# Maxima of the attention scores: unmasked tiles of two heads over 64 partitions each, in the two halves of the array

## The chip, the cores and the metric

One Trainium2 chip, all 8 cores, one launch. Four sequences of 1024 tokens are split two cores to a sequence: a core takes every second token of its sequence as queries (512 rows) and all 1024 as keys. No core waits for another. The metric is device microseconds of the slowest core. Engines are named as in the profile: PE (matrix products; PEld is its weight load), DVE (vector), ACT (scalar), POOL, and SP, which issues DMAs.

## The reference

A transformer layer: layer norm, causal attention with 16 heads of 64, projection, layer norm and residual, then a gated feed-forward net. What matters here is the middle:

```python
q = jnp.einsum('bsd,hed->bhse', x, wq)
k = jnp.einsum('bsd,hed->bhse', x, wk)
scores = jnp.einsum('bhse,bhte->bhst', q, k) / scale
scores = jnp.where(causal_mask, NEG, scores)
weights = jax.nn.softmax(scores, axis=-1)
heads = jnp.einsum('bhst,bhte->bhse', weights, v)
```

## The kernel before

Numbers are carried as pairs of f16, a high part and a low part. Two heads make a pair, u = 0 to 7, since 128 partitions hold 64 values of each of two heads: `k_hi`, `k_lo`, `q_hi`, `q_lo` have the even head in partitions 0 to 63 and the odd head in 64 to 127, two buffers by the parity of u. From these, SP's DMAs build stacked operands for every head: `ks_all` (64 rows of high part over 64 of low part, and a second copy of the high part over mask rows) and `qs_all` (the query's high part twice, and versions with mask rows below).

Every head h goes through these steps:

1. Scores for the maxima (`max_scores`, items "s"). Queries lie on the output's partitions. 4 blocks of 128 queries, 8 tiles of 128 keys, and only tiles up to the diagonal: 2560 columns, packed into 5 banks of 512 (`MAX_BANKS`). Tiles wholly below the diagonal ("full") use k[:, 0] in long products at L691; the two diagonal tiles of a block use the mask rows, one product of 128 columns each at L693. All of these run over 128 partitions. `s_ps` has 2 banks, taken in turn; bank n waits until bank n-2 has been reduced (`max_done` of n-1).
2. DVE's maximum of every bank (`row_max`, L1085), and four small operations that join the parts into `neg_max` (L1095, L1100).
3. A product that turns the maxima to a row (item "m", L627), which ACT (L907) and DVE (L1045) copy into the mask rows of the query operand.
4. Scores with the keys on the partitions (`scores`, items "st", L719, L721, L722), five slots j = 0 to 4 per head; ACT takes the exponential twice (L924 in f32, L927 in f16); POOL, late DVE, makes the low part (L1322, L1109).
5. Products with the values (`values`, items "pv", L751, L752, L755), one head later; DVE divides (L1117, L1121).

Beside it run the products that make k, q, v of later pairs (L581 to L591), the transposes and projection of finished pairs (L575, L800 to L803), with ACT and DVE writing high and low parts (L912, L1062).

The order of all engines comes from one hand-written list. `START` and `START_DVE` cover heads 0 and 1's maxima and head 0's slots. Then `schedule()` goes through slots n = 5h + j. At every slot it places st(h, j); then up to two banks of maxima, as long as the number c of banks placed is below n + 1 + `S_LEAD`, 8 before; then k, q, v or projection work from `beside()`; then "m" of the head that begins two slots later; then pv(h-1, j-1). PE and DVE walk the same list, each strictly in order; for DVE "s" is the reduction, "m" the copy, "misc" the low part, and pv(h, 3) the division.

For the start this means: banks (2,0) and (2,1) at n = 5, (2,2) and (2,3) at n = 6, (2,4) and (3,0) at n = 7, (3,1) and then m(2) at n = 8, (3,2) at n = 9, st(2,0) at n = 10.

Of the kernel before, what the change touches and what calls it, by code (L numbers as in the profile page):

```python
# [85 lines left out]
assert NM == NS  # L86

MAX_ORDER = [3, 2, 0, 1]

# [31 lines left out]
V_BUFS, V_HEADS = 2, 4  # L121
S_LEAD = 8
M_LEAD = 2


def misc_items(*tasks):
# [9 lines left out]
    + [("st", 0, 1), ("s", 1, 2)] + misc_items(("v", 0, 1)) + [("st", 0, 2), ("s", 1, 3)] + misc_items(("v", 0, 0))  # L136
    + [("st", 0, 3), ("s", 1, 4)] + misc_items(("v", 0, 2), ("m", 1, 0)) + [("st", 0, 4)] + misc_items(("v", 0, 3))
)
# [6 lines left out]
    + misc_items(("kd", 1, 0), ("kd", 1, 1), ("qd", 1, 0))  # L145
    + [("st", 0, j) for j in range(NS)]
)
# [76 lines left out]
def build(nc, xk, xo, wq, wk, wv, wo, wg, wu, wd, ident_in, aux_q, aux_k, key_cols, key_ones, out):  # L224
# [11 lines left out]
    with ctx:  # L236
# [37 lines left out]
        p_lo = sb("p_lo", [P, 2, CHUNKS_P, GROUP], F16)  # L274
        part_max = sb("part_max", [P, 2, 6], F32)
        neg_max = sb("neg_max", [P, 2, 2, P], F16)
# [54 lines left out]
        def o_blocks(h, i0, i1):  # L331
# [37 lines left out]
            sem(n) for n in ("misc_filled", "misc_hi", "misc_lo", "m_by_dve"))  # L369
        s_ready, max_done, neg_max_made = (  # L370
            sem(n) for n in ("s_ready", "max_done", "neg_max_made"))
        st_ready, exp_done = sem("st_ready"), sem("exp_done")
# [197 lines left out]
        def _(pe):  # L570
# [92 lines left out]
            def max_scores(h, c):  # L663

                n = h * NM + c
                if n >= 2:
                    pe.wait_ge(max_done, n - 1)
                b, k, q = (h // 2) % K_BUFS, ks[(h // 2) % K_BUFS][h % 2], qs[(h // 2) % K_BUFS][h % 2]
                if h < 2 and c in (0, FIRST_DIAGONAL):
# [4 lines left out]
                    else:  # L674
                        pe.wait_ge(misc_lo, lo_count(misc_at("kd", 0, key_half)))
                if c == 0:
                    if h >= 2:
                        pe.wait_ge(k_stacked[b][h % 2], stackings(h // 2) * 32)
                        pe.wait_ge(q_stacked[b][h % 2], stackings(h // 2) * 32)
                for i, t0, tiles, at in MAX_BANKS[c][0]:  # L680
                    rows = slice(i * P, (i + 1) * P)
# [4 lines left out]
                    if h == 1 and c == FIRST_DIAGONAL:  # L686
                        pe.wait_ge(copied_in, 32)
                    if h < 2 * K_BUFS and c == FIRST_DIAGONAL:
# [123 lines left out]
            for item in ITEMS:  # L812
                if item[0] == "misc":
                    misc(*item[1:])
                elif item[0] == "s":
                    max_scores(*item[1:])
                elif item[0] == "st":
                    scores(*item[1:])
# [57 lines left out]
        def _(act):  # L876
# [25 lines left out]
            def misc(kind, u, half):  # L902
                n = misc_at(kind, u, half)
                act.wait_ge(misc_filled, n + 1)
                if kind == "m":
# [86 lines left out]
        def _(dve):  # L992
# [84 lines left out]
            def row_max(h, c):  # L1077

                n = h * NM + c
                parts, cols = MAX_BANKS[c]  # L1080
                dve.wait_ge(s_ready, n + 1)
                if c == 0 and h >= 2:
# [3 lines left out]
                                        s_ps[:, n % 2, 0:len(parts) * keys].rearrange("p (i k) -> p i k", k=keys),  # L1086
                                        AX_X, ALU.max, negate=True).then_inc(max_done, 1)
                if c == NM - 2 and h == 0:
                    dve.wait_ge(maxima_cleared, 1)
                if c == NM - 2 and h >= 2:  # L1090
                    dve.wait_ge(misc_filled, misc_at("m", h - 2, 0) + 1)
                if c >= NM - 2:
                    k = c - (NM - 2)
                    dve.wait_ge(max_done, n)
                    ts(neg_max_at(h, k), part_max[:, h % 2, 2 + k:3 + k], part_max[:, h % 2, k:k + 1],  # L1095
                       1.0 / MAX_UNIT, ALU.min, ALU.mult)
                if c == NM - 1:
                    dve.wait_ge(max_done, n + 1)
                    for i in range(2, 4):
                        last = ts(neg_max_at(h, i), part_max[:, h % 2, 2 + i:3 + i],  # L1100
                                  part_max[:, h % 2, 2 + i:3 + i], 1.0 / MAX_UNIT, ALU.min, ALU.mult)
                    last.then_inc(neg_max_made, 1)

            def split(h, j):
# [32 lines left out]
            for item in ITEMS_DVE:  # L1137
# [6 lines left out]
                elif item[0] == "s":  # L1144
                    row_max(*item[1:])
                elif item[0] == "copy_k":
                    copy_k(item[1])
# [305 lines left out]
```

## Time and profile before

| | us |
|---|---|
| median of 2 runs | 159.81 (158.37 and 161.24) |
| the profiled execution, time | 159.05 |
| its span on the slowest core (core 2) | 157.3 |
| spans of all cores | 155.6 to 157.3 |
| PE busy | 142.4 (91%) |
| DVE busy | 134.9 (86%) |
| ACT busy | 123.3 (78%) |
| POOL busy | 114.9 (73%) |

The span leaves 1.75 us of the profiled execution's time around it. Busy PE counts the whole record of a product, while records overlap in the pipeline: what the array pays for a product in a stream is the distance from its start to the next one's start, which the chain that ended last shows.

### The profile page before, as it was taken

The numbers are of one execution on the slowest core, as the hardware profiler recorded it, in microseconds if no ns is written. First come the engines' busy times: TensorE is split into PE (matmuls) and PEld (weight loads), VectorE is DVE, ScalarE is ACT, GpSimd is POOL, SyncE is SP. The second block draws the span as 40 slices with busy tenths as digits, with TensorE's granted clock in tenths as the row PEclk, the third lists the DMA queues.
The fourth block names the chain that finished last, engine by engine and source line by source line (L and its number), as shares of the span: only waits on it lengthen the run. The fifth ranks groups of instructions, "written<-read, shape, count | busy, mean of one in ns | idle before, by whom it ended". The sixth has DMA issues, their size and how long they took to land.

```text
span 157.3 us, 5332 instructions; the slowest of 8 cores (155.6 to 157.3 us)
## 1 busy us (share of the span) xinstructions
PE 142.4 (91%) x1971; PEld 104.9 (67%) x1971; DVE 134.9 (86%) x362; ACT 123.3 (78%) x267; POOL 114.9 (73%) x167
## 2 busy tenths in 40 slices
PE   7999868899998999999999989999999999996940
PEld 2343446478867886886788768878877888752720
DVE  3788978998989898999889798979899966979883
ACT  3158769888988979996999799979988999532751
POOL 0568979899969997998799899968777963014162
PEclk9999999999999999999999999999999999999995
DMA  6799856798709752960393069006900000000001
GB/s 132 164 199 214 258 111 144 158 233 206 203 13 218 160 140 47 213 156 27 83 219 74 4 144 211 19 0 153 202 25 0 4 4 0 4 0 0 6 0 67
DMA packets 12426, 16.57 MB, mean 105 GB/s; under 512 B 1712, under 2 KB 7984, under 8 KB 12400
## 3 DMA queue, kind: packets, MB, share of 16 engines
q1 hardware_dynamic: 12256, 16.16, 44.6%
q8 instruction: 16, 0.26, 0.7%
q14 instruction: 10, 0.08, 0.2%
q10 hardware_dynamic: 144, 0.07, 0.1%
HBM read 5.60 MB, written 0.26 MB: 37 GB/s over the span
## 4 chain that ended last, share of the span: by engine, by line
PE 56%; DVE 17%; ACT 9%; DMA 7%; issue 6%; POOL 2%; POOLq 0%; DVEq 0%; SPq 0%; ACTq 0%
PE st_ps L719 8%; PE st_ps L721 6%; PE s_ps L691 5%; PE o_ps L755 4%; PE o_ps L751 4%; PE o_ps L752 4%; DVE part_max L1085 3%; DMA qs_all<-qs_all 3%; DMA x_sb<-xk 3%; PE s_ps L693 3%; ACT p_hi L927 3%; PE misc_ps L588 2%; PE misc_ps L591 2%; PE misc_ps L589 2%; PE st_ps L722 2%
## 5 line engine op out<-in xcount | busy, mean ns | idle before, releaser
L1322 POOL TENSOR_TENSOR p_lo<-p_f,p_hi 128x448 f16<-128x448 f32 (+1 forms) x73 | 77.1, 1075 | 11.5 <-ACT p_hi L927 11.3
L1085 DVE TENSOR_REDUCE part_max<-s_ps 128x1 f32<-128x512 f32 (+1 forms) x80 | 53.9, 683 | 2.0 <-PE s_ps L693 1.3
L924 ACT ACTIVATE p_f<-st_ps 128x448 f32<-128x448 f32 (+1 forms) x80 | 46.6, 582 | 8.6 <-PE st_ps L722 8.2
L927 ACT ACTIVATE p_hi<-st_ps 128x448 f16<-128x448 f32 (+1 forms) x80 | 47.0, 587 | 0.0
L719 PE MATMUL st_ps<-qs_all,ks_all 128*128 128x512 f16 (+7 forms) x128 | 32.9, 285 | 1.4 <-DVE qs_all L1045 0.7
L752 PE MATMUL o_ps<-v_ext,p_hi 128*128 128x64 f16 x300 | 33.0, 193 | 0.0
L751 PE MATMUL o_ps<-v_ext,p_hi 128*128 128x65 f16 x300 | 32.9, 192 | 0.0
L755 PE MATMUL o_ps<-v_ext,p_lo 128*128 128x65 f16 x300 | 29.9, 194 | 0.0
L721 PE MATMUL st_ps<-qs_all,ks_all 65*128 65x448 f16 (+6 forms) x112 | 29.1, 273 | 0.0
L751 PEld LDWEIGHTS o_ps<-v_ext,p_hi 128*128 128x128 f16 x300 | 27.8, 98 | 1.6
L752 PEld LDWEIGHTS o_ps<-v_ext,p_hi 128*128 128x128 f16 x300 | 26.1, 97 | 2.4
L755 PEld LDWEIGHTS o_ps<-v_ext,p_lo 128*128 128x128 f16 x300 | 24.0, 97 | 0.0
L722 PE MATMUL st_ps<-qs_all,ks_all 128*128 128x64 f16 x128 | 23.5, 193 | 0.0
L691 PE MATMUL s_ps<-ks_all,qs_all 128*128 128x512 f16 (+1 forms) x64 | 20.5, 325 | 2.3 <-DMA qs_all<-qs_all 1.5
L722 PEld LDWEIGHTS st_ps<-qs_all,ks_all 128*128 128x128 f16 x128 | 12.6, 98 | 5.2
L693 PE MATMUL s_ps<-ks_all,qs_all 128*128 128x128 f16 x128 | 14.9, 218 | 0.4 <-DVE part_max L1085 0.4
L719 PEld LDWEIGHTS st_ps<-qs_all,ks_all 128*128 128x128 f16 x128 | 11.9, 97 | 3.8 <-issue 1.5
L1282 POOL TENSOR_TENSOR rstd<-veps,minus_half 128x2 f32<-128x2 f32 (+1 forms) x6 | 4.8, 808 | 13.1 <-DVE veps L1010 12.0
L1062 DVE SCALAR_TENSOR_TENSOR k_lo<-misc_ps,k_hi 128x512 f16<-128x512 f32 x13 | 9.0, 689 | 3.4 <-ACT k_hi L912 3.4
L693 PEld LDWEIGHTS s_ps<-ks_all,qs_all 128*128 128x128 f16 x128 | 10.0, 97 | 2.5 <-DVE part_max L1085 0.7
L721 PEld LDWEIGHTS st_ps<-qs_all,ks_all 65*128 65x128 f16 x112 | 10.8, 97 | 0.9
L1062 DVE SCALAR_TENSOR_TENSOR v_ext<-misc_ps,v_ext 128x512 f16<-128x512 f32 x13 | 8.9, 686 | 2.8 <-ACT v_ext L912 2.8
(220 smaller groups left out, 336.5 us busy)
## 6 DMA issues: line engine op xcount, KB each, us to landing
ks_all<-k_hi SPq DMA_DIRECT2D x14, 256.0 KB, 3.4
qs_all<-q_hi SPq DMA_DIRECT2D x14, 192.0 KB, 3.3
ks_all<-k_lo SPq DMA_DIRECT2D x14, 128.0 KB, 3.1
qs_all<-aux_q SPq DMA_DIRECT2D x3, 384.0 KB, 6.0
qs_all<-q_hi SPq DMA_DIRECT2D x14, 64.0 KB, 3.0
qs_all<-q_lo SPq DMA_DIRECT2D x14, 64.0 KB, 2.5
ks_all<-aux_k SPq DMA_DIRECT2D x3, 256.0 KB, 7.6
x_sb<-xk SPq DMA_DIRECT2D x2, 256.0 KB, 4.0
```

The costliest lines, as they stand in the source:

```text
L691: last = mm(o[:, 0:full * P], q[:, 0, rows], k[:, 0, t0 * P:(t0 + full) * P], start=True, stop=True)
L693: last = mm(o[:, (t - t0) * P:(t - t0 + 1) * P], q[:, 1 + t % 2, rows], k[:, 1, t * P:(t + 1) * P], start=True, stop=True)
L719: mm(o, k[:, 0, key], q[:, 0, q0:ROWS], start=True, stop=False)
L721: mm(o[:, GROUP:], k[0:HEAD + 1, 1, key], q[0:HEAD + 1, 3, q1:ROWS], start=False, stop=False)
L722: last = mm(o[:, 0:GROUP], k[:, 1, key], q[:, 3, q0:q1], start=False, stop=True)
L751: mm(o, chunk(p_hi, t), value(t)[:, HEAD:2 * HEAD + 1], start=start, stop=False)
L752: mm(o[:, 0:HEAD], chunk(p_hi, t), value(t)[:, 0:HEAD], start=False, stop=False)
L755: return mm(o, chunk(p_lo, t), value(t)[:, HEAD:2 * HEAD + 1], start=False, stop=stop)
L924: nc.scalar.activation(p_f[:, j, 0:SLOT_WIDTH[j]], scored, ACT.Exp)
L927: nc.scalar.activation(slot_part(p_hi, h, j), scored, ACT.Exp).then_inc(exp_done, 1)
L1085: nc.vector.tensor_reduce(part_max[:, h % 2, cols], s_ps[:, n % 2, 0:len(parts) * keys].rearrange("p (i k) -> p i k", k=keys), AX_X, ALU.m ...
L1322: gp.tensor_tensor(slot_part(p_lo, h, j), p_f[:, j, 0:SLOT_WIDTH[j]], slot_part(p_hi, h, j), ALU.subtract).then_inc(lo_done["pool"], 1)
```

## The change

For heads 2 to 15 the banks are packed anew: the first `FULL` = 3 banks of a head hold only full tiles, the last two only diagonal tiles. The full banks of the two heads of a pair are made together (item "sp"): for every product of the even head over partitions 0 to 63 there follows one of the odd head over partitions 64 to 127, straight from `q_hi` and `k_hi`, into the other bank of `s_ps`. Such a pair of banks waits until both banks of `s_ps` have been reduced. The diagonal banks stay single, over 128 partitions, from the stacked operands; they are the first that wait for the stacking DMAs. Heads 0 and 1 are as before. DVE reduces the two banks of an "sp" one after the other, and has five small operations a head, not four, to join the parts. `S_LEAD` goes from 8 to 11, and the first "sp" stands at the end of `START`. A wait of ACT keeps a later k or q from overwriting the high parts before the products have read them.

```diff
+PAIR_BANKS = [
+    ([(3, 0, 4, 0)], slice(0, 1)),
+    ([(2, 0, 4, 0)], slice(1, 2)),
+    ([(3, 4, 2, 0), (1, 0, 2, 256)], slice(2, 4)),
+    ([(3, 6, 2, 0), (2, 4, 2, 256)], slice(4, 6)),
+    ([(1, 2, 2, 0), (0, 0, 2, 256)], slice(6, 8)),
+]
+FULL = 3
+def bank_number(h, c):
+    if h < 2:
+        return h * NM + c
+    return h // 2 * 2 * NM + (2 * c + h % 2 if c < FULL else 2 * FULL + h % 2 * (NM - FULL) + c - FULL)
-S_LEAD = 8
+S_LEAD = 11
...
-    + [("st", 0, 3), ("s", 1, 4)] + misc_items(("v", 0, 2), ("m", 1, 0)) + [("st", 0, 4)] + misc_items(("v", 0, 3))
+    + [("st", 0, 3), ("s", 1, 4)] + misc_items(("v", 0, 2), ("m", 1, 0)) + [("st", 0, 4), ("sp", 1, 0)]
+    + misc_items(("v", 0, 3))
...
-    + [("st", 0, j) for j in range(NS)]
+    + [("sp", 1, 0)] + [("st", 0, j) for j in range(NS)]
...
-    items, c = list(START), 2 * NM
+    banks = []
+    for u in range(1, PAIRS):
+        banks += [("sp", u, f) for f in range(FULL)] + [("s", h, f) for h in (2 * u, 2 * u + 1) for f in range(FULL, NM)]
+    items, c = list(START), 2 * NM + 2
+    banks.pop(0)
...
-        for _ in range(2):
-            if c < min(n + 1 + S_LEAD, HEADS * NM):
-                items.append(("s", *divmod(c, NM)))
-                c += 1
+        room = 2
+        while room and banks and c < n + 1 + S_LEAD:
+            items.append(banks.pop(0))
+            step = 2 if items[-1][0] == "sp" else 1
+            c, room = c + step, room - step
...
-                if c == 0:
-                    if h >= 2:
-                        pe.wait_ge(k_stacked[b][h % 2], stackings(h // 2) * 32)
-                        pe.wait_ge(q_stacked[b][h % 2], stackings(h // 2) * 32)
-                for i, t0, tiles, at in MAX_BANKS[c][0]:
+                if h >= 2 and c == FULL:
+                    pe.wait_ge(k_stacked[b][h % 2], stackings(h // 2) * 32)
+                    pe.wait_ge(q_stacked[b][h % 2], stackings(h // 2) * 32)
...
+                for i, t0, tiles, at in (PAIR_BANKS if h >= 2 else MAX_BANKS)[c][0]:
...
+            def pair_scores(u, c):
+                n = bank_number(2 * u, c)
+                pe.wait_ge(max_done, n)
+                if c == 0:
+                    pe.wait_ge(misc_hi, misc_at("q", u, 0) + 1)
+                last = [None, None]
+                for i, t0, tiles, at in PAIR_BANKS[c][0]:
+                    for e in range(2):
+                        rows = slice(e * HEAD, (e + 1) * HEAD)
+                        last[e] = mm(s_ps[:, (n + e) % 2, at:at + tiles * P], q_hi[rows, u % 2, i * P:(i + 1) * P],
+                                     k_hi[rows, u % 2, t0 * P:(t0 + tiles) * P], start=True, stop=True)
+                for e in range(2):
+                    last[e].then_inc(s_ready, 1)
...
+                if kind in ("k", "q") and u >= 3:
+                    act.wait_ge(s_ready, bank_number(2 * (u - 2) + 1, FULL - 1) + 1)
...
+            def pair_joins(h, c):
+                n = bank_number(h, c)
+                if c == FULL:
+                    dve.wait_ge(max_done, n)
+                    ts(part_max[:, h % 2, 0:1], part_max[:, h % 2, 2:3], part_max[:, h % 2, 0:1], None, ALU.min
+                       ).then_inc(max_joined, 1)
+                    dve.wait_ge(misc_filled, misc_at("m", h - 2, 0) + 1)
+                if c == NM - 1:
+                    dve.wait_ge(max_done, n)
+                    join(h, 1, 5, 1)
+                    dve.wait_ge(max_joined, h - 1)
+                    join(h, 0, 4, 0)
+                    dve.wait_ge(max_done, n + 1)
+                    join(h, 3, 6, 3)
+                    join(h, 2, 7, 7).then_inc(neg_max_made, 1)
...
+                elif item[0] == "sp":
+                    for h in (2 * item[1], 2 * item[1] + 1):
+                        row_max(h, item[2])
```

## Rows read from the trace of the kernel before

**Rows 1.** Spans and granted clocks of the cores: the slowest, and one other.

```profile
core 2: 157.3 us, clock 0.985
core 6: 155.6 us, clock 0.986
```

**Rows 2.** Busy time by stretch: start, then periods of ten slots; columns in the first line.

```profile
core 2: us, PE busy (x) PEld busy (x) DVE busy (x) ACT busy (x) POOL busy (x), PEclk, DMA share, GB/s
24.00:36.40 12.40, 11.25 (x145) 8.05 (x142) 11.82 (x27) 11.13 (x24) 11.28 (x20) 1.00 0.80 180
36.40:50.40 14.00, 13.49 (x216) 10.61 (x217) 12.89 (x31) 12.92 (x29) 12.22 (x17) 1.00 0.62 153
50.40:65.00 14.60, 14.60 (x232) 11.81 (x233) 13.06 (x31) 12.92 (x29) 13.03 (x22) 1.00 0.58 134
...
80.00:95.30 15.30, 14.70 (x233) 11.72 (x232) 13.67 (x32) 14.24 (x32) 14.12 (x22) 1.00 0.48 109
...
109.90:125.00 15.10, 14.52 (x242) 11.88 (x241) 14.22 (x42) 13.67 (x31) 11.82 (x13) 1.00 0.27 62
```

**Rows 3.** Pieces of the chain that ended last: start, time paid, what.

```profile
53.70 0.22 PE s_ps L691
...
80.49 0.03 PE st_ps L722
```

**Rows 4.** Groups of instructions by shape, whole run: busy us, mean ns of one.

```profile
L1085 DVE TENSOR_REDUCE part_max<-s_ps 128x1 f32<-128x512 f32 x64 | 43.1, 683 | 1.9 <-PE s_ps L693 1.3
L752 PE MATMUL o_ps<-v_ext,p_hi 128*128 128x64 f16 x300 | 33.0, 193 | 0.0
L691 PE MATMUL s_ps<-ks_all,qs_all 128*128 128x512 f16 x32 | 11.8, 378 | 0.0
```

**Rows 5.** DVE in order of time before st(2,0): start, length, instruction.

```profile
29.23 1.28 DVE L1085 TENSOR_REDUCE part_max<-s_ps 128x1 f32<-128x512 f32 x2
30.42 0.68 DVE L1062 SCALAR_TENSOR_TENSOR k_lo<-misc_ps,k_hi 128x512 f16<-128x512 f32 x1
...
33.53 0.21 DVE L1095 TENSOR_SCALAR neg_max<-part_max 128x1 f16<-128x1 f32 x1
33.65 0.33 DVE L1100 TENSOR_SCALAR neg_max<-part_max 128x1 f16<-128x1 f32 x2
33.90 0.68 DVE L1085 TENSOR_REDUCE part_max<-s_ps 128x1 f32<-128x512 f32 x1
34.50 0.68 DVE L1062 SCALAR_TENSOR_TENSOR q_lo<-misc_ps,q_hi 128x512 f16<-128x512 f32 x1
35.09 0.68 DVE L1085 TENSOR_REDUCE part_max<-s_ps 128x1 f32<-128x512 f32 x1
35.81 0.42 DVE L1045 CAST qs_all<-misc_ps 1x256 f16<-1x256 f32 x1
36.26 0.69 DVE L1085 TENSOR_REDUCE part_max<-s_ps 128x1 f32<-128x512 f32 x1
```

**Rows 6.** The chain that ended last, at st(2,0) and at a bank that waited.

```profile
36.48 0.38 PE st_ps L719
...
93.31 0.69 DVE part_max L1085
94.00 0.05 issue
94.05 0.28 PE s_ps L691
```

**Rows 7.** PE in order of time, two successive banks of head 9.

```profile
77.63 0.38 PE L691 MATMUL s_ps<-ks_all,qs_all 128*128 128x512 f16 x1
...
78.90 0.27 PE L691 MATMUL s_ps<-ks_all,qs_all 128*128 128x256 f16 x1
```

**Rows 8.** DVE in order of time, beside the same two banks.

```profile
77.94 1.28 DVE L1085 TENSOR_REDUCE part_max<-s_ps 128x1 f32<-128x512 f32 x2
79.25 0.42 DVE L1045 CAST qs_all<-misc_ps 1x256 f16<-1x256 f32 x1
```

**Rows 9.** PE in order of time, a product over 65 partitions between two over 128.

```profile
79.92 0.38 PE L719 MATMUL st_ps<-qs_all,ks_all 128*128 128x512 f16 x1
...
80.14 0.35 PE L721 MATMUL st_ps<-qs_all,ks_all 65*128 65x448 f16 x1
...
80.33 0.19 PE L722 MATMUL st_ps<-qs_all,ks_all 128*128 128x64 f16 x1
```

More of the change, by code:

```diff
@@ L86 @@
 assert NM == NS
+PAIR_BANKS = [
[6 more added lines that the diff above has]
+FULL = 3
+assert len(PAIR_BANKS) == NM
+def bank_number(h, c):
+    if h < 2:
+        return h * NM + c
+    return h // 2 * 2 * NM + (2 * c + h % 2 if c < FULL else 2 * FULL + h % 2 * (NM - FULL) + c - FULL)
 MAX_ORDER = [3, 2, 0, 1]
@@ L274, in build @@
         p_lo = sb("p_lo", [P, 2, CHUNKS_P, GROUP], F16)
-        part_max = sb("part_max", [P, 2, 6], F32)
+        part_max = sb("part_max", [P, 2, 8], F32)
         neg_max = sb("neg_max", [P, 2, 2, P], F16)
@@ L369, in build @@
             sem(n) for n in ("misc_filled", "misc_hi", "misc_lo", "m_by_dve"))
-        s_ready, max_done, neg_max_made = (
-            sem(n) for n in ("s_ready", "max_done", "neg_max_made"))
+        s_ready, max_done, max_joined, neg_max_made = (
+            sem(n) for n in ("s_ready", "max_done", "max_joined", "neg_max_made"))
         st_ready, exp_done = sem("st_ready"), sem("exp_done")
@@ L663, in max_scores @@
             def max_scores(h, c):
-                n = h * NM + c
+                n = bank_number(h, c)
                 if n >= 2:
@@ L675, in max_scores @@
                         pe.wait_ge(misc_lo, lo_count(misc_at("kd", 0, key_half)))
-                if c == 0:
-                    if h >= 2:
-                        pe.wait_ge(k_stacked[b][h % 2], stackings(h // 2) * 32)
-                        pe.wait_ge(q_stacked[b][h % 2], stackings(h // 2) * 32)
-                for i, t0, tiles, at in MAX_BANKS[c][0]:
+                if h >= 2 and c == FULL:
+                    pe.wait_ge(k_stacked[b][h % 2], stackings(h // 2) * 32)
+                    pe.wait_ge(q_stacked[b][h % 2], stackings(h // 2) * 32)
+                    if h < 2 * K_BUFS:
+                        pe.wait_ge(spare_in[b], 32)
+                for i, t0, tiles, at in (PAIR_BANKS if h >= 2 else MAX_BANKS)[c][0]:
                     rows = slice(i * P, (i + 1) * P)
@@ L687, in max_scores @@
                         pe.wait_ge(copied_in, 32)
-                    if h < 2 * K_BUFS and c == FIRST_DIAGONAL:
+                    if h < 2 and c == FIRST_DIAGONAL:
                         pe.wait_ge(spare_in[b], 32)
@@ L816, in _ @@
                     max_scores(*item[1:])
+                elif item[0] == "sp":
+                    pair_scores(*item[1:])
                 elif item[0] == "st":
@@ L1077, in row_max @@
             def row_max(h, c):
-                n = h * NM + c
-                parts, cols = MAX_BANKS[c]
+                n = bank_number(h, c)
+                parts, cols = (PAIR_BANKS if h >= 2 else MAX_BANKS)[c]
                 dve.wait_ge(s_ready, n + 1)
@@ L1087, in row_max, with join, first_joins @@
                                         AX_X, ALU.max, negate=True).then_inc(max_done, 1)
+            def join(h, to, a, b):
+                part = [part_max[:, h % 2, i:i + 1] for i in (a, b)]
+                return ts(neg_max_at(h, to), part[0], part[1], 1.0 / MAX_UNIT, ALU.min, ALU.mult)
+            def first_joins(h, c):
+                n = bank_number(h, c)
                 if c == NM - 2 and h == 0:
                     dve.wait_ge(maxima_cleared, 1)
-                if c == NM - 2 and h >= 2:
-                    dve.wait_ge(misc_filled, misc_at("m", h - 2, 0) + 1)
                 if c >= NM - 2:
@@ L1094, in row_max @@
                     dve.wait_ge(max_done, n)
-                    ts(neg_max_at(h, k), part_max[:, h % 2, 2 + k:3 + k], part_max[:, h % 2, k:k + 1],
-                       1.0 / MAX_UNIT, ALU.min, ALU.mult)
+                    join(h, k, 2 + k, k)
                 if c == NM - 1:
@@ L1099, in row_max @@
                     for i in range(2, 4):
-                        last = ts(neg_max_at(h, i), part_max[:, h % 2, 2 + i:3 + i],
-                                  part_max[:, h % 2, 2 + i:3 + i], 1.0 / MAX_UNIT, ALU.min, ALU.mult)
+                        last = join(h, i, 2 + i, 2 + i)
                     last.then_inc(neg_max_made, 1)
+            def pair_joins(h, c):
+                n = bank_number(h, c)
+                if c == FULL:
[11 more added lines that the diff above has]
+                    join(h, 2, 7, 7).then_inc(neg_max_made, 1)
             def split(h, j):
@@ L1145, in _ @@
                     row_max(*item[1:])
+                    (pair_joins if item[1] >= 2 else first_joins)(*item[1:])
+                elif item[0] == "sp":
+                    for h in (2 * item[1], 2 * item[1] + 1):
+                        row_max(h, item[2])
                 elif item[0] == "copy_k":
```

## The prediction

> **What bounds the kernel now.** I read the spans of the cores first: they lie within 1.7 us of each other at one clock, so core 2 stands for all [rows 1]. The sum below is made against its execution, 159.05 us (span 157.3 and 1.75 around it); the median of the two runs shown, 159.81, is 0.76 above.
>
> Then busy time by stretch. From the first slot of head 2 (36.4 us) to 125 us there are six periods of ten slots, 14.0 to 15.3 us each. PE is busy in all 14.60 us of the second, and idle for 0.6 us at most in any; its clock is granted in full (1.00, the 2.4 GHz level). DVE is busy 13.06 of the same 14.60 us, ACT 12.92, POOL 13.03 [rows 2]. So PE sets the pace there, but three engines follow at about 90%: a gain on PE is cut off after about 1 us in a period. In the stretch before, 24 to 36.4 us, DVE has only 0.58 us without work, PE 1.15 [rows 2]. There both are the bound.
>
> What a column costs is read from the chain that ended last: 0.22 us for 512 columns, 0.03 for 64 [rows 3], though the records are 0.378 and 0.193 us [rows 4]. The difference, 0.16 us in both, is the way through the array, and lies under later products.
>
> **What the change saves on PE.** A pair still issues 2 x 2560 columns. Of these 2 x 1536 are in full banks (512, 512, 256 + 256) and run two by two, if the halves work side by side: 1536 columns a pair are no longer paid, 3 x 0.216 = 0.65 us. Seven pairs: **-4.5 us**. The counts of products and weight loads stay 24 a pair.
>
> **The start, +3.1 us.** With a lead of 11, the ten slots' list puts sp(1,0) into the start, sp(1,1) at n = 5, sp(1,2) at 6, both diagonal banks of head 2 at 7, both of head 3 at 8, and only then m(2). DVE walks this order: ten reductions stand before its copy for m(2), where seven did. In the trace DVE goes without a gap from 29.23 to this copy at 35.81, and st(2,0) begins at 36.48, after it [rows 5, 6]. A reduction is paid with 0.60 us (29.23 to 30.42 for two), a join with 0.12 (33.53 to 33.65) [rows 5]. So: three reductions 1.8; six more joins 0.7 (five each for heads 2 and 3 against four for head 2); and sp(1,1) can be filled only after both reductions of sp(1,0), with nothing else for DVE to do: 0.05 from a reduction's end to the products [rows 6], 0.38 for the products [rows 4], 0.04 back, and the 0.08 by which reductions otherwise overlap, 0.55 us. Sum 3.05. PE's own work before st(2,0) doesn't shrink: eight banks' time (1.7 us) before, four pairs and four singles after. What is late is st(2,0), and behind it ACT, POOL and pv(1,0), which waits for DVE's division of head 0. DVE has three reductions less to do later, but later it is not the bound. Bounds: 1.8 (reductions alone) to 3.5 (the division too is behind one more reduction).
>
> **The wait for both banks, +2.25 us.** Before, a bank waited for the reduction two banks back. An sp waits for the last one too. sp(u,1) and sp(u,2) stand two slots behind the bank before, and I cost them at nothing: the low part or the copy lies between, and slots are 1.45 us. But sp(u,0) stands one slot behind the last diagonal bank, in the third and fourth slot of an odd head. The trace shows that place: the bank at 77.63 is reduced up to 79.22, PE is ready for the next at 78.90 [rows 7, 8]. That is 0.32 us of stall and 0.05 of handing over; the fifth join adds 0.12. I take 0.45 us. Behind it in PE's queue are pv(·,3) and the next head's st, so ACT waits too. Five pairs (u = 3 to 7; sp(2,0) falls into the start): 2.25. Bounds: 1.5 (0.3 each) to 3.5 (0.7 each).
>
> **Changing the shape, +2.0 us.** After st(2,0) there are 17 sp, each entered from products over 128 partitions and left to them: 34 changes. No row has one. Nearest is a product over 65 partitions between two over 128: 448 columns from 80.14 to 80.33, 0.19 us, which is its columns alone [rows 9]; by this a change is free. The other end is a full drain, 0.193 - 0.03 = 0.16 us, with a weight load that can't go ahead, 0.03: 0.19 [rows 4]. I take 0.06, near the free end, since a load that can't go ahead costs 0.03 and a part of the drain seems likely. Bounds 0 to 6.5.
>
> The Trainium skill, "TensorEngine Tiling (Array Packing)", section Tiling Modes, says that a change of tiling mode, not just of the tile, drains the engine. That speaks against this change. By the page, with the drain at the dear end, the sum would be 166.3 us; by the row, with free changes, 159.9.
>
> **At nothing.** The fifth join of a head after the start: twelve of 0.12 us, hidden by DVE's 1.5 us of idle time in a period of PE's [rows 2], and paid if DVE is the bound (1.4). The wait for the stacking DMAs three slots later: hidden already, for PE's idle time in these periods is under 0.6 us [rows 2]; SP's queue and its transfers don't change. ACT's new wait looks back 11 slots. The reductions keep 512 elements each.
>
> **The sum.** 159.05 - 4.5 + 3.1 + 2.25 + 2.0 = **161.9 us**, 1.8% over the profiled execution and 1.3% over the median. Own range 160 to 164.
>
> **Rivals.**
>
> *The drain is paid in full.* Place: both edges of each sp. 0.19 in place of 0.06 for 34 changes: +4.4, so 166.3. For it: products over 128 partitions before and after would find an empty array. Against it: [rows 9]. It decides above 0.12 us a change, where the sum passes 164. This is what the rule of the skill's page named above amounts to.
>
> *The halves don't run side by side.* Then nothing is saved: 161.9 + 4.5 = 166.4. For it: no row has two products at once; the chain pays one after the other [rows 3]. Against it: the two have different partitions and different banks of s_ps, so nothing in the program orders them.
>
> *PE alone sets the time.* The start isn't delayed and the new waits don't bite, since the lead of three more banks lets DVE catch up: 159.05 - 4.5 + 2.0 = 156.5, and 154.5 with free changes. For it: PE busy in the whole of a period, DVE with 1.5 us to spare [rows 2]. Against it: DVE's gapless stretch before st(2,0) [rows 5]. It decides where st(2,0) begins no later than 37.5 us.
>
> **How the numbers follow.** My forecast has 0.56, the full drain 0.13, halves in turn 0.09, PE alone 0.22. A measurement of this kernel can tell about 2%, some 3.2 us. Of the forecast's 0.56 I put 0.16 above 2%, the rest within, since 161.9 lies close to that bound. The two dear rivals are slower: together 0.38. Of PE alone 0.18 is faster by over 2%, 0.04 within. Within 2%: 0.40 + 0.04 = 0.44. The range 156 to 166.5 leaves out about half of PE alone and half of the dear rivals, some 0.2. With the unknown costs at their ends the sum runs from 159.05 - 4.5 + 1.8 + 1.5 + 0 = 157.9 to 159.05 - 4.5 + 3.5 + 3.5 + 6.5 = 168.1.
>
> **What would show it.** Saving: the two products of an sp start within a few hundredths of a microsecond of each other, and the chain pays 0.22 us for both. Start: the first L719 of head 2 near 39.5 us (its copy on DVE near 39), with ten reductions ahead. Wait: PE idle ahead of sp(u,0), released by L1085, about 0.45 us five times, and none ahead of the two others. Changes: from the last product before an sp to its first, and from its last to the next, the columns plus 0.06 us; 0.19 would be the full drain. Pace: periods of ten slots near 14.6 us, DVE above 92% in them. The forecast is wrong if the periods fall to 14.1 us or st(2,0) comes before 37.5 (then faster), or if an sp takes 0.4 us of array time (then slower).

## The result, and the profile after

| | before | after |
|---|---|---|
| median, us | 158.72 (10 runs) | 167.29 (11 runs) |
| ratio to before | | 1.053 [1.050, 1.056] |
| profiled execution, us | 159.05 | 165.98 |
| span of its slowest core | 157.3 | 164.2 |
| PE / DVE busy, us | 142.4 / 134.9 | 143.7 / 136.6 |

The change costs 5.3%. The forecast was 161.9 with a range to 166.5. Ratios and their intervals leave out runs in which some cores were slowed down, while the medians are over all runs.

The cores lie closer together than before [rows 1], so no single core is to blame. The rows after, answering to [rows 1]:

```profile
core 3: 164.2 us, clock 0.985
...
core 7: 163.6 us, clock 0.976
```

Where the time went is read from the starts of st(h,0), the first slot of a head, on the slowest core of either trace. st(2,0) goes from 36.48 to 39.91 (+3.43), st(12,0) from 109.78 to 115.74 (+5.96, so +2.53 in between), the end from 157.3 to 164.2 (+6.9, another +1.0 behind head 12). Every period of ten slots loses, and in one place. The stretch from st(odd,0) to st(even,0), called the odd half below, takes 7.18 us instead of 6.40 in most periods (from head 3 it takes 7.51 instead of 6.91, from head 9 7.88 instead of 7.27). The stretch from st(even,0) to st(odd,0), the even half, takes 7.90 instead of 8.10.

Busy time by stretch, kernel after, with the limits moved to the same slots as in [rows 2] (the start, three periods, the last; then two stretches of the start):

```profile
core 3: us, PE busy (x) PEld busy (x) DVE busy (x) ACT busy (x) POOL busy (x), PEclk, DMA share, GB/s
24.00:39.90 15.90, 12.18 (x139) 7.19 (x137) 13.94 (x35) 10.52 (x22) 11.53 (x20) 0.89 0.73 163
39.90:54.40 14.50, 13.54 (x220) 10.11 (x217) 12.78 (x33) 12.84 (x28) 12.01 (x16) 1.00 0.55 135
54.40:69.50 15.10, 14.62 (x235) 11.24 (x233) 13.12 (x33) 13.03 (x28) 13.29 (x23) 1.00 0.57 132
...
84.90:100.70 15.80, 14.61 (x235) 11.24 (x233) 13.83 (x34) 13.90 (x31) 14.07 (x23) 1.00 0.45 102
...
115.70:131.00 15.30, 13.61 (x234) 10.90 (x231) 13.83 (x40) 12.22 (x28) 10.79 (x12) 1.00 0.22 49
...
28.00:30.00 2.00, 0.48 (x2) 0.10 (x2) 1.46 (x3) 0.52 (x2) 1.85 (x5) 0.89 0.38 93
30.00:32.00 2.00, 2.00 (x7) 0.74 (x6) 1.29 (x2) 0.44 (x1) 1.39 (x4) 0.50 0.87 204
```

PE was busy in all of 14.60 us of the second period; now it is busy for 14.62 of 15.10, the same work with a gap. DVE's busy time hardly moves (13.06 to 13.12). The period is longer, yet no engine is busy for a larger share of it: work waits in turn. And near 30 us the granted clock is 0.50, the 1.2 GHz level, after a stretch in which PE was busy for a quarter of the time. In the kernel before, the granted clock is 1.00 on every core from 24 to 36 us.

DVE in order of time before st(2,0), kernel after, answering to [rows 5]:

```profile
28.18 1.28 DVE L1131 TENSOR_REDUCE part_max<-s_ps 128x1 f32<-128x512 f32 x2
30.16 1.29 DVE L1131 TENSOR_REDUCE part_max<-s_ps 128x1 f32<-128x512 f32 x2 [0.70 <-PE s_ps L734]
32.19 0.69 DVE L1108 SCALAR_TENSOR_TENSOR k_lo<-misc_ps,k_hi 128x512 f16<-128x512 f32 x1 [0.73 <-ACT k_hi L958]
...
38.64 0.57 DVE L1138 TENSOR_SCALAR neg_max<-part_max 128x1 f16<-128x1 f32 x4
39.24 0.41 DVE L1091 CAST qs_all<-misc_ps 1x256 f16<-1x256 f32 x1
```

Ten reductions stand before the copy, and DVE waits 0.70 us for sp(1,1) to be filled: PE and DVE take turns there, which the forecast had put at 0.55.

The waits of the kernel after, between 39.9 and 130 us:

```profile
PEld s_ps L734 <- DVE part_max L1131: 4.9, 7, 1.4
PE s_ps L734 <- DVE part_max L1131: 3.5, 5, 1.2
...
DVE k_lo L1108 <- ACT k_hi L958: 2.4, 5, 0.9
...
PE st_ps L761 <- DVE qs_all L1091: 1.2, 1, 1.2
```

PE waits five times at paired banks, always at sp(u,0), and once at st(13,0). A step further up, DVE's low part of k waits for ACT. That wait is not new, as rows of the kernel before show further down; new is what hangs on it.

PE in order of time, kernel after, at sp(5,0), and then at sp(5,1) (the bracket is the idle time before):

```profile
83.08 0.19 PE L764 MATMUL st_ps<-qs_all,ks_all 128*128 128x64 f16 x1
83.76 0.39 PE L734 MATMUL s_ps<-k_hi,q_hi 64*128 64x512 f16 x2 [0.49 <-DVE part_max L1131]
...
86.34 0.19 PE L764 MATMUL st_ps<-qs_all,ks_all 128*128 128x64 f16 x1
86.46 0.39 PE L734 MATMUL s_ps<-k_hi,q_hi 64*128 64x512 f16 x2
86.79 0.28 PE L607 MATMUL misc_ps<-w_hi,xT_hi 128*128 128x256 f16 x1
```

Two products of 512 columns are over in one record of 0.39 us: the halves work side by side. From 86.34, a product of 64 columns (0.03), the pair starts after 0.12, and after the pair the next product after 0.33 instead of 0.216. Each change of shape is about 0.10 us. At sp(5,0) PE stands from 83.11 to 83.76, 0.65 us. The change into the pair lies inside this wait and isn't paid on top: in f1_again below, which has no change of shape, PE stands 0.65 us at the same place.

The chain that ended last, kernel after, through the odd half of heads 7 to 8 (start, time paid, what):

```profile
77.88 0.21 PE st_ps L761
...
78.84 0.40 ACT p_hi L973
79.25 0.08 issue
79.32 0.11 ACT k_hi L958
79.44 0.58 issue
80.02 0.69 DVE k_lo L1108
80.71 0.60 DVE part_max L1131
...
81.79 0.49 DVE q_lo L1108
...
82.30 0.68 DVE part_max L1131
82.98 0.12 DVE part_max L1160
83.10 0.61 DVE part_max L1131
83.71 0.05 issue
83.76 0.39 PE s_ps L734 x2
...
84.98 0.28 PE st_ps L761
```

The chain leaves PE at st(7,0), goes through ACT's exponential and high part of k and DVE's low part of k, then through three reductions with joins and q's low part between them, and comes back to PE at sp(5,0) for the pv that the next slot stands behind. It takes 7.1 us from st to st, of which PE's columns are a small part.

Before, the chain in the odd halves from heads 5, 7 and 11 was PE alone. From heads 3 and 9 it already ran through ACT and DVE: the bank at 94.05 in [rows 6] is the end of such a stretch. DVE in order of time, kernel before, in the half from head 7, and then the chain in the half from head 9:

```profile
75.77 0.69 DVE L1062 SCALAR_TENSOR_TENSOR k_lo<-misc_ps,k_hi 128x512 f16<-128x512 f32 x1 [0.57 <-ACT k_hi L912]
...
89.15 0.40 ACT p_hi L927
...
89.63 0.62 ACT k_hi L912
...
90.27 0.69 DVE k_lo L1062
90.96 0.60 DVE part_max L1085
```

So k's low part waited for ACT before, too. In most periods that cost PE nothing, since a bank needed only the reduction two banks back.

### The profile page after: what moved, and what is told of

Its sections match the earlier page's. It is cut to its first block, busy times and chain, and to the rows that moved or that the text cites. A ratio compares the mean times of both kernels' runs of the same rounds, so it can differ in the third digit from the quotient of the medians.

```text
span 164.2 us, 5368 instructions; the slowest of 8 cores (163.6 to 164.2 us)
## 1 busy us (share of the span) xinstructions
PE 143.7 (88%) x1971; PEld 101.6 (62%) x1971; DVE 136.6 (83%) x376; ACT 123.5 (75%) x267; POOL 115.2 (70%) x167
## 4 chain that ended last, share of the span: by engine, by line
PE 38%; DVE 30%; ACT 15%; issue 10%; DMA 3%; POOL 2%; POOLq 0%; DVEq 0%; SPq 0%; ACTq 0%
DVE part_max L1131 11%; PE st_ps L761 5%; ACT p_hi L973 5%; PE s_ps L734 4%; PE st_ps L763 3%; PE o_ps L793 3%; DMA x_sb<-xk 3%; ACT p_f L970 3%; PE o_ps L797 3%; PE o_ps L794 3%; ACT v_ext L958 2%; DVE k_lo L1108 2%; PE misc_ps L614 2%; DVE q_lo L1108 2%; DVE neg_max L1138 1%
## 5 line engine op out<-in xcount | busy, mean ns | idle before, releaser
L1131 DVE TENSOR_REDUCE part_max<-s_ps 128x2 f32<-128x512 f32 (+1 forms) x80 | 52.6, 682 | 1.3 <-PE s_ps L734 0.7
L734 PE MATMUL s_ps<-k_hi,q_hi 64*128 64x512 f16 (+1 forms) x56 | 8.6, 347 | 6.4 <-DVE part_max L1131 6.3
L720 PE MATMUL s_ps<-ks_all,qs_all 128*128 128x128 f16 x128 | 12.5, 218 | 0.3 <-DVE part_max L1131 0.2
L958 ACT ACTIVATE k_hi<-misc_ps 128x512 f16<-128x512 f32 x13 | 7.8, 603 | 3.7 <-PE misc_ps L617 3.7
```

Source lines behind the costliest of these rows:

```text
L734: last[e] = mm(s_ps[:, (n + e) % 2, at:at + tiles * P], q_hi[rows, u % 2, i * P:(i + 1) * P], k_hi[rows, u % 2, t0 * P:(t0 + tiles) * P], ...
L1131: nc.vector.tensor_reduce(part_max[:, h % 2, cols], s_ps[:, n % 2, 0:len(parts) * keys].rearrange("p (i k) -> p i k", k=keys), AX_X, ALU.m ...
```

## Experiments

Half periods below are those of the middle core by span (before: st(2,0) at 35.35 us, odd half 6.40, even half 8.10, span 156.3; after: 39.43, 7.18, 7.90, span 163.7). "H4 to H12" is the time from st(4,0) to st(12,0), four periods: 59.40 before, 61.37 after. Before and after, the half periods of the eight cores agree to 0.03 us.

### What a change of shape costs: m1_shapes

84 products on zeros follow the kernel after, over 128, 64 and 65 partitions in turns; the time of the run holds them and is not compared.

```diff
+            for _ in range(6):
+                probe(0, ALL, CH)
+                probe(0, LOWER, CH)
+            for _ in range(6):
+                probe(0, LOWER, CH)
+                probe(1, UPPER, CH)
```

> The changed kernel with rows of zero products put at its end, before the last part: 512 columns over 128 partitions, over the lower 64, the two in turn, lower and upper 64 into two banks in turn, 128 and 65 in turn, and 64 columns over 128 and the lower 64 in turn. Theory A (a change of shape costs 0.10 us on either side, whatever the products): a turn of 128 and 64 takes 0.32 us per product where rows of one shape take 0.216; with 64 columns 0.13 in place of 0.03; lower and upper take 0.22 for both; 65 partitions cost nothing more. Theory B (the 0.10 us in the changed kernel is a weight load or a semaphore, not the shape): turns of 128 and 64 take 0.216. Theory C (a full drain): 0.16 us or more on either side, 0.38 per product.

The groups by shape, of the products of this probe:

```profile
L911 PE MATMUL st_ps<-zeros 128*128 128x512 f16 x20 | 6.5, 383 | 0.0
...
L911 PE MATMUL st_ps<-zeros 64*128 64x512 f16 x26 | 5.5, 379 | 0.0
L911 PE MATMUL st_ps<-zeros 65*128 65x512 f16 x6 | 2.3, 380 | 0.0
L911 PE MATMUL st_ps<-zeros 128*128 128x64 f16 x24 | 2.3, 196 | 0.0
```

The length of one product tells nothing of the shape. The distance of starts does (worked out from the records):

```
128 after 128, 512 columns             216 ns
64 after 64, same half                 216 ns
64 and 128 in turns, 512 columns       318 to 323 ns   (+104)
lower and upper half in turns          7 ns within a pair, 216 ns from pair to pair
65 and 128 in turns                    218 ns
128 after 128, 64 columns               29 ns
64 and 128 in turns, 64 columns        131 to 136 ns   (+104)
```

So a full bank made in pairs saves 0.216 us and costs 0.208 for its two changes. Per pair of heads: 3 x 0.216 - 6 x 0.104 = **0.03 us**. By this estimate the change has next to nothing to give, even where PE sets the pace.

### The changes taken away: f1_no_change, f1_again

Both run this edit: the even head's products go over all 128 partitions, the odd head's are cut to 64 columns, so a paired bank costs about the same columns with no change of shape.

```diff
-                        last[e] = mm(s_ps[:, (n + e) % 2, at:at + tiles * P], q_hi[rows, u % 2, i * P:(i + 1) * P],
-                                     k_hi[rows, u % 2, t0 * P:(t0 + tiles) * P], start=True, stop=True)
+                        cols = HEAD if e else tiles * P
+                        last[e] = mm(s_ps[:, (n + e) % 2, at:at + cols], q_hi[:, u % 2, i * P:(i + 1) * P],
+                                     k_hi[:, u % 2, t0 * P:t0 * P + cols], start=True, stop=True)
```

> The paired products run over all 128 partitions and the odd head's are cut to 64 columns, so the saving stays and no shape changes; the maxima of the full tiles are not the heads' own (the even bank sums both heads, the odd bank keeps older values), the work of all other engines and all waits stay. Theory A (0.10 us a change, 34 changes after the start, 0.03 to 0.06 us paid for the short products instead): 2 to 3 us faster than the changed kernel, about 164.7 us. Theory B (the waits for both banks and DVE set the pace, and a faster PE only waits longer): within 1 us of the changed kernel, 166.3 to 167.5.

> The kernel without changes of shape once more, for its profile: paired products over all 128 partitions, the odd head's cut to 64 columns; the even bank sums both heads and the odd bank keeps older values. Theory A (DVE's queue sets the pace in the odd head's slots): no 0.1 us gaps around the paired products, but longer waits in front of them, by about as much; time within 1 us of 167.3. Theory B (the changes of shape are paid): 2 to 3 us below the changed kernel.

Ratios 1.053 [1.044, 1.061] and 1.051 [1.016, 1.085], as the changed kernel. The half periods are read from the second run: 7.18 and 7.89. PE's gaps at sp(u,1) and sp(u,2) are gone, and nothing is gained. At sp(u,0) PE stands as long as in the changed kernel, and in the even half it now stands 0.27 us at the product of item m, which waits for DVE's low part of v. Its waits and weight-load waits, 42 to 116 us:

```profile
PE s_ps L734 <- DVE part_max L1131: 3.8, 6, 1.2
...
PEld misc_ps L653 <- DVE v_ext L1108: 1.2, 4, 0.3
```

In the odd half the changes don't lie on the path. In the even half PE does pay four of them, but a second path, through ACT's and DVE's parts of v, is about as long, so taking the changes away shortens neither half. The forecast's sum had added them as if PE alone counted.

### The wait moved: w1_late, l12_lead

w1_late puts sp(u,0) at the end of its slot, behind pv; l12_lead places all banks one slot earlier (`S_LEAD = 12`).

```diff
-            items.append(banks.pop(0))
+            bank = banks.pop(0)
+            (late if bank[0] == "sp" and bank[2] == 0 else items).append(bank)
...
+        items += late
```

> The first paired bank of each pair, sp(u,0), goes to the end of its slot, behind the products with the values, for PE and DVE alike. Theory A (PE stands still there 0.65 to 1.35 us because the last single bank is still being reduced): the stalls at the paired banks fall from 4.3 us to under 1 and the time by 2.5 to 4 us, to about 164. Theory B (DVE as a whole is behind, so PE waits for it somewhere else): the waits of PE move to another line and the time stays within 1 us of 167.3.

> A lead of 12 banks in place of 11: sp(u,0) comes a slot earlier, in the fourth slot of an odd head, which holds the copy of the maxima but not the division; the single banks come a slot earlier too. Theory A (the waits come from an uneven spread of DVE's work over the slots): the waits at the paired banks change place and sum, 2 to 4 us less of them, and the time falls by 1 to 3 us. Theory B (only the sum of DVE's work and the start count): within 1 us of 167.3, or slower by one more bank ahead of the start.

w1_late: 1.070 [1.060, 1.081], odd half still 7.18, even half 8.06. The wait goes from the bank to st(even,0), which stands behind the copy in the same DVE queue:

```profile
PE st_ps L763 <- DVE qs_all L1093: 3.9, 6, 0.7
```

l12_lead: 1.086 [1.073, 1.099], 7.43 and 8.31. Neither more room in PE's order nor more lead helps: the wait doesn't go away when sp(u,0) is placed elsewhere on PE.

### Less for DVE: d1_half, fd_both, j1_join

d1_half reduces only half the columns of each paired bank (its maxima are not the reference's); fd_both does this and has no changes of shape. j1_join moves the odd head's four joins behind the copy for m.

```diff
+                if h >= 2 and c < FULL:
+                    scored = scored[:, :, 0:keys // 2]
```

```diff
-                    (pair_joins if item[1] >= 2 else first_joins)(*item[1:])
+                    if item[1] >= 2 and item[1] % 2 and item[2] == NM - 1:
+                        held.append(item[1:])
+                    else:
+                        (pair_joins if item[1] >= 2 else first_joins)(*item[1:])
```

> The changed kernel, but DVE reduces only the first half of the columns of every paired bank (half of each part), so the maxima of the full tiles leave out half of the keys; 42 reductions fall from 0.60 to about 0.33 us, 11 us of DVE's work in all. Theory A (after the start DVE's queue is behind in the odd head's slots, and it is this queue and not PE's own time that makes PE wait): the waits at the paired banks nearly vanish, periods of ten slots fall from 15.4 to 14.5 us or below, and the time falls by 5 us or more, to 162 or below. Theory B (the changes of shape alone cost what is lost): the start gains 1 to 2 us and the periods stay above 15.1 us; 165 or above.

> Products without changes of shape and halved paired reductions together (maxima of the full tiles are not the heads' own: the even bank sums both heads, the odd bank keeps older values, and half of the keys are left out). Alone, neither moved the even heads' five slots (7.90 us each). Theory A (there PE with its changes and DVE with its reductions end together, so that one alone can't help): the even heads' slots fall to 7.4 to 7.7 us. Theory B (ACT or POOL sets them): they stay at 7.9.

> The four joins of the odd head, which stand on DVE between the last single reduction and the copy for the next head's m, go behind that copy; nothing else moves. Theory A (two chains end together at the first slot of an even head: the copy, and sp(u,0) with its wait for the last reduction): taking 0.5 us out of the one leaves the other, and the odd heads' five slots stay at 7.18 us. Theory B (the joins ahead of the copy alone are what the odd head lost): they fall to about 6.6 us.

d1_half: 1.034 [1.014, 1.054], yet both half periods are unchanged (7.18, 7.90); what it saves lies in the start and behind head 12. fd_both: 7.18 and 7.78, so the even half gives way a little only when the changes and the reductions go together. j1_join: 7.11. My theory that DVE's amount of work sets the period fell here. The odd half is the same 7.18 to the hundredth with half the paired reductions and without a change of shape. The chain shown above says why: no paired reduction is in it, all three reductions are those of diagonal banks, and of PE's work only what lies between sp(u,0) and the next st.

### Both ends at once: j1w1_both

Late sp(u,0) and late joins.

> The joins behind the copy, and sp(u,0) at the end of its slot. Theory A (both chains shortened at once): the odd heads' five slots fall from 7.18 us to 6.5 to 6.8, six times, and PE's time from one st(2u,0) to the next to 14.6 to 14.7 us; the start stays 3.4 us late; the spans of cores without a fallen clock are 2 to 3 us below those of the changed kernel (163.6), near 161. Theory B (PE and its changes of shape set the odd half): they stay above 7.0.

1.048 [1.024, 1.072]. The odd half falls to 6.69, and the even half grows to 8.5, since the bank that was put off makes sp(u,1) wait:

```profile
PE s_ps L736 <- DVE part_max L1133: 3.8, 7, 0.6
```

### The start: s1_start, c1_warm

s1_start leaves heads 2 and 3 in single banks with the lead of 8, and goes to 11 from slot 10 on. c1_warm issues eight products on zeros before sp(1,1).

```diff
+PAIRED = 4
-        while room and banks and c < n + 1 + S_LEAD:
+        while room and banks and c < n + 1 + (S_LEAD if n >= 2 * NS else 8):
```

```diff
+                    if item == ("sp", 1, 1):
...
+                        for _ in range(8):
+                            mm(misc_bank(free), zeros[:, 0:P], zeros[:, :], start=True, stop=True)
```

> Heads 2 and 3 are made in single banks as before, with the lead of 8 until the tenth slot, and 11 from there; pairs from u = 2 on. Theory A (ten reductions ahead of the copy for m(2) delay everything behind by 3.4 us): st(2,0) begins at 36.5 us, no clock falls near 30 us, and the time is 2.5 to 3.5 us below the changed kernel, about 164.3. Theory B (the three banks done early are given back later): st(2,0) at 36.5 us, but the next periods are longer and the time stays within 1 us of 167.3.

> The changed kernel with eight zero products of 512 columns in front of sp(1,1), into the bank that the next k product writes, where PE otherwise waits from about 27 to 29.5 us. Theory A (the wait near 29 us lets the clock fall to 1.2 GHz on the cores, and the core on which it falls longest sets the time): the clock stays granted in full on all or nearly all cores near 30 us, the spans draw closer, and the time is 1 to 3 us below the changed kernel, 164.5 to 166. Theory B (the fall lies beside DVE's queue and costs nothing): the clock stays, the time stays within 0.5 us of 167.3.

s1_start: 164.22 us, 1.037 [1.033, 1.041]; st(2,0) is back at 35.39, but heads 2 to 4 take 16.63 us instead of 14.47: about half of the gain is given back where the three banks of lead are made up. c1_warm: 1.042 [1.023, 1.061], which alone doesn't tell it from the changed kernel; the clock and the start do. Busy time by stretch, c1_warm, the same two microseconds as above, and no fall of the clock:

```profile
28.00:30.00 2.00, 1.54 (x8) 0.50 (x7) 1.52 (x4) 0.27 (x1) 1.85 (x4) 1.00 0.51 99
30.00:32.00 2.00, 1.76 (x12) 0.72 (x11) 1.90 (x4) 1.47 (x3) 1.14 (x5) 1.00 0.91 245
```

The granted clock is 1.00 there on all eight cores. st(2,0) is at 38.47 on the middle core (38.2 to 39.8 on the eight, against 39.3 to 39.9 in the changed kernel), so the start without a fall costs 3.12 us, and the fall adds 0.96.

### The loop broken: x1_order, x1_no_change

From the chain: only DVE's order is edited, in pairs u = 3 to 7. The low part of k goes behind the reduction of the even head's last bank, that of q behind the copy for m.

```diff
+for u in range(3, PAIRS):
+    for low, behind in ((("misc", "k", u, 1), ("s", 2 * u - 4 + 2, NM - 1)), (("misc", "q", u, 0), ("misc", "m", 2 * u - 2, 0))):
+        if ITEMS_DVE.index(low) < ITEMS_DVE.index(behind):
+            ITEMS_DVE.remove(low)
+            ITEMS_DVE.insert(ITEMS_DVE.index(behind) + 1, low)
```

> Only DVE's order is changed: in the odd half of a period the low part of k stands behind the reduction of the even head's last diagonal bank instead of ahead of it, and the low part of q behind the copy for m instead of ahead of two reductions. Theory A (the odd half is a loop: st(odd,0), ACT's exponentials, ACT's high part of k, DVE's low part of k, three reductions with the joins and the low part of q between them, sp(u,0), pv, st(even,0); PE's columns and the length of the paired reductions are not in it): the wait before sp(u,0) goes from 0.55 us to under 0.1, the odd half from 7.18 to about 6.6, the even half stays at 7.9, the time falls by some 3 us to 164.5. Theory B (mending one wait opens another of the same size, as in the run with late sp and joins): the odd half falls, the even half grows by as much, and the time stays within 1 us of 167.3.

> The same order of DVE, and no change of shape: of a paired bank the even head's products run over all 128 partitions and the odd head's make 64 columns only, so the maxima of those banks are not the reference's. Theory A: with the loop through DVE shortened PE's columns count again, so this run is 0.2 to 0.4 us a half period shorter than the one with the order alone (odd half 6.4, even half 7.5 to 7.7). Theory B: half periods as in the run with the order alone, since another loop holds them.

The odd half falls from 7.18 to 6.56, the even half goes from 7.90 to 8.03, H4 to H12 from 61.37 to 58.69: below the 59.40 of the kernel before. The ratio is 1.034 [1.022, 1.047], st(2,0) being as late as after. DVE in order of time in an odd half, and PE's waits, 42 to 125 us, on the same core:

```profile
77.86 0.20 DVE L1165 TENSOR_SCALAR part_max<-part_max 128x1 f32<-128x1 f32 x1
78.34 0.69 DVE L1136 TENSOR_REDUCE part_max<-s_ps 128x2 f32<-128x512 f32 x1 [0.28 <-PE s_ps L725]
78.95 0.57 DVE L1143 TENSOR_SCALAR neg_max<-part_max 128x1 f16<-128x1 f32 x4
79.43 0.68 DVE L1113 SCALAR_TENSOR_TENSOR k_lo<-misc_ps,k_hi 128x512 f16<-128x512 f32 x1
```

```profile
PE st_ps L766 <- DVE qs_all L1096: 1.2, 1, 1.2
PE s_ps L739 <- DVE part_max L1136: 0.6, 2, 0.4
```

DVE no longer waits for ACT there, PE's waits at paired banks fall from 3.5 to 0.6 us, and the even half grows by 0.13, not by 0.6. Theory A holds: the odd half was a loop from PE through ACT's and DVE's parts of k back to PE. With PE setting the pace again, the changes of shape count, if not in full: x1_no_change has 6.50 and 7.89, 0.2 us a period less, where six changes are 0.62 and its four short products cost some 0.12. What takes the rest was not tried.

The 0.71 us by which H4 to H12 beats the kernel before doesn't come from the paired banks where PE is the pace. In the two periods that PE paced before (14.50 us each) x1_order takes 14.60. It gains in the two whose chain already ran through ACT and DVE: from 15.04 to 14.62 and from 15.36 to 14.87. The new order was not run on the kernel before, so how much of this gain needs the paired banks at all stays open.

### What is left: s1_x1_order, best1, best2

best1 is s1_start with every sp late and the joins put off. s1_x1_order is s1_start with the new order. best2 has pairs from head 6 on only, a lead that grows from 8 to 11 by one in every five slots, the new order, and the copy for m of head 13 ahead of the last paired reductions:

```diff
+PAIRED = 6
+        while room and banks and c < n + 1 + min(S_LEAD, 8 + max(0, n - 7) // NS):
...
+ITEMS_DVE.remove(("misc", "m", HEADS - 3, 0))
+ITEMS_DVE.insert(ITEMS_DVE.index(("sp", PAIRS - 1, 2)), ("misc", "m", HEADS - 3, 0))
```

> A version from what was found: heads 2 and 3 in single banks as before, all paired banks at the end of their slots, the odd head's joins behind the copy. Theory A (start, odd half and the late copy at the end are three separate losses): st(2,0) near 36.4 us, odd heads' slots 6.5 to 6.8, the wait of 1.2 us before st(13,0) gone; 159.5 to 161.5 us, within 2% of the kernel before, and not faster than it, since a paired bank saves 0.216 us and two changes cost 0.208. Theory B (mending one opens another wait): 162 or above.

> Heads 2 and 3 in single banks with the short lead at the start, and the new order of DVE. Theory A: the two gains add up, 164.2 - 3 = 161, still above the kernel before, since a paired bank saves 0.216 us and its two changes cost 0.208. Theory B: 164, as without the order.

> All that was found, together: heads 2 to 5 in single banks, pairs from head 6 on; the lead of maxima grows from 8 to 11 by one in every five slots from slot 12 to 22; the new order of DVE; and DVE's copy for m of head 13 ahead of the reductions of the last paired bank. Theory A (the whole loss was DVE's and its order's: 3.4 us at the start or 2.3 where the lead is built in a burst, 0.6 in every odd half, 0.8 in the tail; the paired banks themselves are worth 3 x 0.216 - 6 x 0.104 = 0.03 us a pair): st(2,0) near 35.0, heads 2 to 4 within 0.5 us of before, no gap over 0.5 us before a paired bank, head 12 near 8.0, so 158.5, within 1% of before. Theory B (three more reductions have to be paid somewhere): 160 or more, ratio over 1.01, with the gaps moved into heads 3 to 6.

| | ratio to before | st(2,0) | head 2 to 4 | H4 to H12 | head 12 to 13 |
|---|---|---|---|---|---|
| before | | 35.35 | 13.90 | 59.40 | 8.02 |
| after | 1.053 [1.050, 1.056] | 39.43 | 14.47 | 61.37 | 8.83 |
| best1 | 1.028 [1.014, 1.042] | 36.12 | 16.58 | 61.21 | 7.68 |
| s1_x1_order | 1.015 [1.008, 1.023] | 35.01 | 16.17 | 58.68 | 8.83 |
| best2 | 1.014 [1.009, 1.018] | 35.12 | 15.19 | 60.04 | 7.64 |

In best2 head 4 takes 9.41 us instead of 8.10, and from st(2,0) to st(5,0) 2.60 us are lost (the middle core is the odd one here: on the other seven heads 2 to 4 take 14.84, head 4 takes 9.49, and 2.33 are lost). That is no less than where the lead was built in a burst (2.21 in s1_x1_order). So the lead that the paired banks need, three more reductions before PE can go on, was paid both ways. My theory that a slow build hides it fell with best2. No version reaches the kernel before.

## Why the forecast missed

Against the profiled execution it was 165.98 - 161.9 = 4.1 us short; the median is another 1.3 up. On the middle core the loss of 7.37 us of span is 4.08 to st(2,0), 0.57 in heads 2 to 4, 1.97 in H4 to H12, 0.75 behind it.

**The saving: mechanism right, counted too often.** Halves run side by side, 7 ns apart, at 216 ns a pair. But the 4.5 us are those of all 21 paired banks. Four of them stand before st(2,0), where the forecast itself has DVE as the bound and says that PE's work doesn't shrink; the 17 behind it are worth 3.7. The Trainium skill, "TensorE: Matmul & The Clock Gate", Part 3, says that products in different row groups run concurrently, started some 4 ns apart. The runs agree that they run at once, and measure 7 ns.

**The start: right, with a term left out.** +3.1 forecast, 3.12 without the fall of the clock, by the ten reductions, the joins and the turns of PE and DVE that it named. The fall to 1.2 GHz behind the emptier stretch was not foreseen: 0.96 us on the middle core.

**Changing the shape: mis-sized.** 0.06 taken, 0.104 measured; over 34 changes 3.5 us instead of 2.0, of which the five into sp(u,0) lie inside the waits. The row of [rows 9] had misled: a product over 65 partitions is no change of shape at all (218 ns in turns with 128), so this free end was no evidence. The Trainium skill, "TensorEngine Tiling (Array Packing)", section Tiling Modes, says that a change of mode drains the engine, the rule that was weighed as a rival. The runs agree that each change between 128 and 64 rows costs; they measure 0.104 us, below the 0.19 that the forecast had put on a full drain.

**The wait for both banks: right place, wrong size, and a path that was not seen.** PE waits at sp(u,0), five times, and not at the other two, as forecast. But it stood for 0.99, 0.65, 0.65, 1.35 and 0.65 us: 4.29 in all, where 2.25 had been taken. The step of the forecast that failed is this term, the reading of [rows 7, 8]: it priced one reduction's end against one product, and took DVE's queue ahead of that reduction as given. That queue hangs on ACT. k's low part waits for ACT's high part, which stands behind the exponential of st(odd,0), and three reductions, the joins and q's low part stand behind it. Since sp(u,0) waits for the last of these reductions, PE comes to hang on the whole way in all five halves, not in two. x1_order shows it: with the two low parts moved the odd half is 0.62 us shorter.

**"At nothing": failed in one place, and one was left out.** The joins costed at nothing lie in that loop (j1_join gets 0.07 back). And a wait that the forecast doesn't name: DVE's copy for m of head 13 stands behind both reductions of sp(7,2) and the statistics of the output: st(13,0) waits 1.2 us, head 12 takes 0.8 longer.

**PE as the pace: failed.** The sum added PE's terms, -4.5 + 2.25 + 2.0, as if PE set the time between. Their signs are right, but they don't add: f1_again pays none of the changes and is no faster, since the loop holds the odd half and the path through v the even one. "DVE above 92%" did not come (13.12 of 15.10 is 87%): here a loop set the pace with no engine full.

Of the rivals, the full drain (166.3) and halves in turn (166.4) came near in time, but not by their mechanisms: a change costs about half of the drain's 0.19, and taking all changes away gained nothing; and the halves do run together. PE alone was far off.

## To carry to other kernels

Price an unusual tile by what it costs to enter and leave it, not by its columns alone: here two halves of 512 columns save 0.216 us and two changes give 0.208 back. By these figures such products can pay only where several follow each other without a product of another shape between. Where an edit makes a product wait for the reduction just before it, follow that reduction's queue back to the engine it waits for in turn. If the path comes back to the product's own engine, that stretch lasts as long as the loop, and less work outside the loop changes nothing in it. The loop may already stand in the trace before the change, as here in two of the odd halves. Then look for what in the loop can stand behind it: two low parts moved in DVE's order were worth more than every edit of PE's.

## What was not expected of the hardware

A change between 128 and 64 partitions costs 0.104 us, as much for 64 columns as for 512, while 65 partitions against 128 costs nothing (218 against 216 ns). And a start that left PE busy for 0.36 to 1.10 us of the 2 from 28 to 30 us was followed by the granted clock's lower level, 0.50, on every core of the profiled execution; eight spare products took it away (c1_warm).
